# Layer 1's first chunk in three passes, the second fold on GpSimd, lookups one to a step

**Profiler page.** How to read it: one execution, slowest core, us unless ns; L and a number is a source line. 1 busy time by engine, 2 the same in 40 slices (tenths; PEclk the granted TensorE clock), 3 DMA queues, 4 the chain that set the end, 5 groups by cost and what they waited for, 6 DMA issues and landing times.

```text
span 1756.5 us, 27145 instructions
## 1 busy us (share of the span) xinstructions
PE 1695.7 (97%) x6935; PEld 1286.7 (73%) x6935; DVE 1545.1 (88%) x4029; ACT 1483.6 (84%) x5364; POOL 1350.1 (77%) x1086
## 2 busy tenths in 40 slices
PE   0899999999999999999999999999999999999998
PEld 0677777777777777777777777777777777777776
DVE  2699998999999899998989999899998889989995
ACT  2788988888888888888888898888988888888895
POOL 7588868987688976989679886898768997666650
PEclk9999999999999999999999999999999999999999
DMA  4312212212212212221221221221221221221100
GB/s 108 109 55 82 70 51 81 82 45 80 79 47 79 83 54 66 82 65 61 79 80 45 83 80 43 79 83 46 77 79 53 72 83 46 74 78 63 55 1 1
DMA packets 86943, 117.56 MB, mean 67 GB/s; under 512 B 14801, under 2 KB 37073, under 8 KB 86786
## 3 DMA queue, kind: packets, MB, share of 16 engines
q1 hardware_dynamic: 78594, 111.62, 19.6%
q0 software_dynamic: 8192, 4.21, 1.8%
HBM read 107.52 MB, written 8.26 MB: 66 GB/s over the span
## 4 chain that ended last, share of the span: by engine, by line
PE 75%; DVE 11%; issue 6%; ACT 4%; POOL 3%; DMA 0%; DVEq 0%; POOLq 0%; ACTq 0%
PE g_ps L731 21%; PE g_ps L732 21%; PE g_ps L733 21%; PE c_ps L716 10%; DVE run L555 7%; DVE run L563 3%; POOL emb L322 2%; ACT scaled L425 2%; ACT g_ps L434 1%; PE c_ps L709 1%; POOL z L343 1%; POOL scaled L336 0%; PE xt_ps L701 0%; POOL z_far L348 0%; DVE sum L539 0%
## 5 line engine op out<-in xcount | busy, mean ns | idle before, releaser
L425 ACT ACTIVATE scaled<-g_ps,emb 128x128 f32<-128x128 f32 x3072 | 892.2, 421 | 41.9 <-PE g_ps L733 41.2
L731 PE MATMUL g_ps<-w_hi,p_hi 128*128 128x512 f32 x2048 | 911.6, 445 | 10.5 <-DVE run L563 7.9
L733 PE MATMUL g_ps<-w_hi,p_lo 128*128 128x512 f32 x2048 | 802.0, 392 | 0.0
L732 PE MATMUL g_ps<-w_lo,p_hi 128*128 128x512 f32 x2048 | 801.4, 391 | 0.0
L434 ACT ACTIVATE g_ps<-g_ps,emb 128x128 f32<-128x128 f32 x2048 | 593.1, 388 | 161.8 <-PE g_ps L733 161.7
L555 DVE SCALAR_TENSOR_TENSOR run<-g_ps,emb,run 128x128 f32<-128x128 f32 x2048 | 575.9, 343 | 54.4 <-PE g_ps L733 18.4
L731 PEld LDWEIGHTS g_ps<-w_hi,p_hi 128*128 128x128 f32 x2048 | 384.7, 188 | 169.6 <-issue 57.7
L336 POOL TENSOR_TENSOR scaled<-scaled 128x512 f32<-128x512 f32 x256 | 337.2, 1317 | 206.5 <-ACT scaled L425 189.5
L732 PEld LDWEIGHTS g_ps<-w_lo,p_hi 128*128 128x128 f32 x2048 | 385.0, 188 | 129.8 <-issue 60.5
L733 PEld LDWEIGHTS g_ps<-w_hi,p_lo 128*128 128x128 f32 x2048 | 384.3, 188 | 83.5
L563 DVE TENSOR_TENSOR run<-g_ps,run 128x512 f32<-128x512 f32 x512 | 352.5, 688 | 96.5 <-ACT g_ps L434 74.6
(11 more groups left out here) (109 smaller groups left out, 428.1 us busy)
## 6 DMA issues: line engine op xcount, KB each, us to landing
z<-x_rows SPq DMA_DIRECT2D x252, 256.0 KB, 4.2
x_here<-x_rows SPq DMA_DIRECT2D x63, 256.0 KB, 2.9
z_far<-x_rows SPq DMA_DIRECT2D x63, 256.0 KB, 4.6
x_rows<-xt SPq DMA_DIRECT2D x126, 64.0 KB
emb<-tbl,ids_sb POOLq DMA_INDIRECT x256, 2.5
z<-W_top SPq DMA_DIRECT2D x2, 512.0 KB, 4.8
z<-w_a SPq DMA_DIRECT2D x1, 384.0 KB, 3.9
z<-w_b SPq DMA_DIRECT2D x1, 384.0 KB, 4.5
```

The source lines that it names most:

```text
L425: last = act.activation(scaled[:, step % SCALED_BUFS, (at * HPB + j) * N2:(at * HPB + j + 1) * N2], ring(step, slot)[:, j * N2:(j + 1) * N ...
L731: pe.matmul(to, hi, w_hi, start=True, stop=False)
L732: pe.matmul(to, hi, w_lo, start=False, stop=False)
L733: pe.matmul(to, lo, w_hi, start=False, stop=True).then_inc(ready, 1)
```

**Starting point.**

| what | value |
|---|---|
| median of 3 runs | 1758.82 us (1757.76 to 1759.66) |
| the profiled execution | 1758.33 us, span 1756.5 us |
| TensorE (PE) matmul | 1695.7 us, 97% of the span |
| VectorE (DVE) | 1545.1 us, 88% |
| ScalarE (ACT) | 1483.6 us, 84% |
| GpSimd (POOL) | 1350.1 us, 77% |
| granted TensorE clock | 1.00 |

**Computes.**

```
e = stack([tbl_f[ids[:, f]] for f in range(32)], axis=1)     # 1024 x 32 fields x 32
def cin(inputs, filters):                                    # filters 1024 x 128 and 4096 x 128
    x0 = prev = inputs
    for W in filters:
        z = einsum('bhd,bmd->bhmd', x0, prev).reshape(b, h * m, d)
        cur = relu(einsum('bpd,pn->bnd', z, W[0]))
        prev = cur; outs.append(cur)
    return sum(concatenate(outs, axis=1), axis=-1)           # 1024 x 256
h = concatenate([cin(e, (filter_0, filter_1)), dense_ctx], axis=1)
h = relu(h @ W_top1 + b_top1)
h = relu(h @ W_top2 + b_top2)
y = h @ W_top3
```

**Change tried.** The first full chunk of layer 1 (of groups 2 and later) is rounded to fp32r on ScalarE (`high`), its remainder is taken on VectorE (`low`), and TensorE multiplies three fp32r passes for it in place of one fp32 matmul. For groups 3 and later `high` is at slot -22 (slot 10), `low` at slot -19 (slot 13) and the matmuls at slot -16 (slot 16; before: -18, slot 14). The second fold of a group's runs goes from VectorE (slot 21) to GpSimd (second step of the period), but for the last group. Lookups go one to a step, with three buffers of `emb` in place of two; those of tile 1 begin one period earlier. Two small operations at the start split the chunk's weights.

```diff
+PASSES = 1
-LOOKUP_STEPS = (PER_TILE - 3) * STEPS
+EMB_BUFS = 3
+LAST_LOOKUP = (PER_TILE - 3) * STEPS - 1
+LOOKUPS = {}
+for tile in range(1, TILES):
+    for field in range(FIELDS):
+        at = (tile - 1) * PER_TILE * STEPS + LAST_LOOKUP - (FIELDS - 1 - field)
+        if tile == 1:
+            at = -STEPS + (LAST_LOOKUP + STEPS) * field // (FIELDS - 1)
+        LOOKUPS.setdefault(at, []).append((tile, field))
...
         elif n == 2:
             places, far, relu = [-9, -6, -3, 2, 4], (-8, -5), (6, 7, 9)
+            split = [(-18, -14)]
         else:
-            places, far, relu = [-18, -11, -4, 2, 4], (-8, -5), (6, 7, 9)
+            places, far, relu = [-16, -11, -4, 2, 4], (-8, -5), (6, 7, 9)
+            split = [(-22, -19)]
...
-JOIN_SLOT = [5, 21, 29]
+JOIN_SLOT = [5, None, 29]
+SECOND_FOLD_BLOCK = 1
...
+            def fold_runs(g):
+                runs = run[:, g % 2, :, :, :]
+                pool.wait_ge(runs_halved, g + 1)
+                pool.tensor_tensor(runs[:, :, 0, :], runs[:, :, 0, :], runs[:, :, 1, :], ALU.add)\
+                    .then_inc(layer2_ready, 1)
...
+                    if g >= 1 and c == SECOND_FOLD_BLOCK:
+                        fold_runs(g - 1)
...
+            def high(g, i):
+                act.wait_ge(z_ready, (g - 2) * FULL + i + 1)
+                if g > 2:
+                    act.wait_ge(chunk_done, (g - 1) * CHUNKS + i + 1)
+                act.activation(z_hi[:, i, :], chunk(g % 2, SPLIT[i]), ACT.Copy).then_inc(z_hi_ready, 1)
...
+            def low(g, i):
+                dve.wait_ge(z_hi_ready, (g - 2) * PASSES + i + 1)
+                dve.tensor_tensor(z_lo[:, i, :], chunk(g % 2, SPLIT[i]), z_hi[:, i, :].bitcast(F32), ALU.subtract)\
+                    .then_inc(z_lo_ready, 1)
...
+                    if g > 1 and i < PASSES:
+                        pe.wait_ge(z_lo_ready, (g - 2) * PASSES + i + 1)
+                        pe.matmul(c_ps[:, :], w0_hi[:, i, :], z_hi[:, i, :], start=(k == 0), stop=False)
+                        pe.matmul(c_ps[:, :], w0_hi[:, i, :], z_lo[:, i, :], start=False, stop=False)
+                        last = pe.matmul(c_ps[:, :], w0_lo[:, i, :], z_hi[:, i, :], start=False, stop=False)
```

More of the change, by code:

```diff
@@ L54, in layer1_slots @@
 def layer1_slots():
-    chunks, far_hi, far_lo, p_hi, p_lo, sum1 = {}, {}, {}, {}, {}, {}
+    chunks, far_hi, far_lo, p_hi, p_lo, sum1, z_hi, z_lo = {}, {}, {}, {}, {}, {}, {}, {}
     for n in range(1, GROUPS):
@@ L59, in layer1_slots @@
         if n == 1:
-            places, far, relu = [4, 6, 8, 10, 11], (6, 8), (13, 13, 14)
+            places, far, relu, split = [4, 6, 8, 10, 11], (6, 8), (13, 13, 14), []
         elif n == 2:
             places, far, relu = [-9, -6, -3, 2, 4], (-8, -5), (6, 7, 9)
+            split = [(-18, -14)]
         else:
-            places, far, relu = [-18, -11, -4, 2, 4], (-8, -5), (6, 7, 9)
+            places, far, relu = [-16, -11, -4, 2, 4], (-8, -5), (6, 7, 9)
+            split = [(-22, -19)]
         chunks.update((start + s, (n, k)) for k, s in enumerate(places))
@@ L67, in layer1_slots @@
             table[start + s] = n
-    return chunks, far_hi, far_lo, p_hi, p_lo, sum1
-CHUNKS_AT, FAR_HI_AT, FAR_LO_AT, P_HI_AT, P_LO_AT, SUM1_AT = layer1_slots()
+        for i, (hi, lo) in enumerate(split):
+            z_hi[start + hi], z_lo[start + lo] = (n, i), (n, i)
+    return chunks, far_hi, far_lo, p_hi, p_lo, sum1, z_hi, z_lo
+CHUNKS_AT, FAR_HI_AT, FAR_LO_AT, P_HI_AT, P_LO_AT, SUM1_AT, Z_HI_AT, Z_LO_AT = layer1_slots()
 XE_SLOT, T_SLOT, XT_SLOT = 13, 16, 18
-JOIN_SLOT = [5, 21, 29]
+JOIN_SLOT = [5, None, 29]
+SECOND_FOLD_BLOCK = 1
 Z1_GROUP, Z1_SLOT = PER_TILE - 2, 20
@@ L111, in dlrm_tower @@
         ids_sb = sb("ids_sb", [P, TILES, FIELDS], mybir.dt.int32)
-        emb = sb("emb", [P, 2, FIELDS, DIM])
+        emb = sb("emb", [P, EMB_BUFS, FIELDS, DIM])
         xe = sb("xe", [P, PER_TILE, FIELDS, STEPS])
@@ L116, in dlrm_tower @@
         z = sb("z", [P, 2, FULL, COLS])
+        z_hi = sb("z_hi", [P, PASSES, COLS], F32R)
+        z_lo = sb("z_lo", [P, PASSES, COLS], F32R)
+        w0_hi = sb("w0_hi", [P, PASSES, N1], F32R)
+        w0_lo = sb("w0_lo", [P, PASSES, N1], F32R)
         z_far = sb("z_far", [P, 2, COLS])
@@ L164, in dlrm_tower @@
         h1 = [z[:, 0, :, :],
-              emb[:, :, :, :].rearrange("p t f d -> p (t f d)").rearrange("p (o b) -> p o b", b=HALF)]
+              emb[:, 0:2, :, :].rearrange("p t f d -> p (t f d)").rearrange("p (o b) -> p o b", b=HALF)]
         h1_hi, h1_lo = ([w[:, a * 4 * HALF:(a + 1) * 4 * HALF].rearrange("p (o b) -> p o b", b=HALF) for a in range(2)]
@@ L185, in dlrm_tower @@
         ident_ready = sem("ident_ready")
-        gathered = sem("gathered")
+        gathered = [sem("gathered_even"), sem("gathered_odd")]
         w0_summed = sem("w0_summed")
@@ L203, in dlrm_tower @@
         z_ready = sem("z_ready")
+        z_hi_ready = sem("z_hi_ready")
+        z_lo_ready = sem("z_lo_ready")
+        w0_hi_ready = sem("w0_hi_ready")
+        w0_lo_ready = sem("w0_lo_ready")
         z_far_ready = sem("z_far_ready")
@@ L256, in scalar_of @@
             d, tile = step % DIM, step // DIM
-            return emb[:, tile % 2, slot * HPB + j, d:d + 1]
+            return emb[:, tile % EMB_BUFS, slot * HPB + j, d:d + 1]
         def ring(step, slot):
@@ L322, in gather @@
                 pool.indirect_dma_start(
-                    out=emb[:, tile % 2, field, :], out_offset=None, in_=tables[field],
+                    out=emb[:, tile % EMB_BUFS, field, :], out_offset=None, in_=tables[field],
                     in_offset=bass.IndirectOffsetOnAxis(ap=ids_sb[:, tile, field:field + 1].bitcast(U32), axis=0),
-                ).then_inc(gathered, 16)
+                ).then_inc(gathered[tile % 2], 16)
             def add_first(step):
@@ L357, in _ @@
                 gather(0, field)
-            pool.wait_ge(gathered, FIELDS * 16)
+            pool.wait_ge(gathered[0], FIELDS * 16)
             for groups in (slice(1, 2), slice(2, PER_TILE)):
@@ L362, in _ @@
             for g in range(-1, GROUPS):
-                tile, gt = max(g, 0) // PER_TILE, g % PER_TILE
-                more = g >= 0 and tile + 1 < TILES
                 for c in range(STEPS):
@@ L372, in _ @@
                             far_product(g + 2)
-                    if more and gt == 0 and c == 0:
-                        if tile == 0:
+                    if g >= 1 and c == SECOND_FOLD_BLOCK:
+                        fold_runs(g - 1)
+                    for tile, field in LOOKUPS.get(g * STEPS + c, []):
+                        if tile == 1 and field == 0:
                             pool.wait_ge(dense_t, 2)
@@ L378, in _ @@
                             pool.wait_ge(first_x_v, 3)
[L379 to L386, removed]
+                        if tile >= EMB_BUFS and field == 0:
+                            groups = (tile - EMB_BUFS + 1) * PER_TILE
+                            pool.wait_ge(ga_scaled, groups * STEPS * A_BANKS)
+                            pool.wait_ge(added, groups * STEPS * ACC_OPS)
+                        gather(tile, field)
                     if 0 <= step < ALL_STEPS:
@@ L392, in copy_xe @@
             def copy_xe(tile):
-                act.wait_ge(gathered, (tile + 1) * FIELDS * 16)
+                act.wait_ge(gathered[tile % 2], (tile // 2 + 1) * FIELDS * 16)
                 act.wait_ge(xt_made, tile * PER_TILE - 1)
                 for groups in (slice(0, 1), slice(1, PER_TILE)):
-                    rows = emb[:, tile % 2, :, :].rearrange("p f (g c) -> p g f c", c=STEPS)[:, groups, :, :]
+                    rows = emb[:, tile % EMB_BUFS, :, :].rearrange("p f (g c) -> p g f c", c=STEPS)[:, groups, :, :]
                     act.activation(xe[:, groups, :, :], rows, ACT.Copy).then_inc(xe_ready, 1)
@@ L449, in period @@
                         relu_high(P_HI_AT[at])
+                    if at in Z_HI_AT:
+                        high(*Z_HI_AT[at])
                     if at in FAR_HI_AT:
@@ L467, in _ @@
             act.wait_ge(w0_summed, 1)
+            act.activation(w0_hi[:, :, :], w0_sum[:, 0:PASSES, :], ACT.Copy).then_inc(w0_hi_ready, 1)
             act.activation(w0_far_part[:, :, :], w0_sum[:, FULL:FULL + 2, :], ACT.Copy).then_inc(w0_far_hi_ready, 1)
@@ L485, in copy_first @@
                     .then_inc(first_x_a, 1)
-            act.wait_ge(gathered, FIELDS * 16)
+            act.wait_ge(gathered[0], FIELDS * 16)
             copy_first(0)
@@ L572, in join @@
                     dve.wait_ge(runs_halved, g + 1)
+                    dve.wait_ge(layer2_ready, g)
                     dve.tensor_tensor(runs[:, :, 0, :], runs[:, :, 0, :], runs[:, :, 1, :], ALU.add)\
@@ L604, in period @@
                     at, block, slot = g * SLOTS + s, g * STEPS + s // BANKS, s % BANKS
+                    if at in Z_LO_AT:
+                        low(*Z_LO_AT[at])
                     if at in FAR_LO_AT:
@@ L632, in _ @@
```

(21 more changed lines are left out.)

**Predicted.** The prediction took TensorE to bound the steady groups. A new wait of 1.3 us less 0.18 us saved costs about 1.15 us a group, 70 us in 61 groups; 1758.8 + 70 gives 1829 us, range 1804 to 1845.

**After the run.** Slower: a run takes 12.1% more time than it did.

The changed kernel takes 1971.78 us (median of 4 runs, 1968.4 to 1972.82) beside 1758.85 us for the one before: 1.1208 times as long, 95% interval 1.1188 to 1.1227, or 213 us more. The forecast was 1829 us.

A forecast was written before the change was run, and what follows sets the result against it.

The forecast's parts named there:

- The place of the wait: At slot 16 TensorE must wait for VectorE's remainder, queued ahead of VectorE's slot 13; the wait returns in each period.
- The length of the wait: Remainder done near 1014.6 us, TensorE at its chunk at 1013.33: a wait of about 1.3 us a group.
- The fold, left out of the sum: Second fold to GpSimd, which has room: takes 0.68 us from VectorE, the remainder gives as much back; not on the chain.
- TensorE's clock: No clock term in the forecast for TensorE; an fp32r pass was taken at 0.23 us.
- The saving of 0.18 us a group by three passes: On TensorE, three fp32r passes of 0.23 us replace one fp32 chunk of 0.86 us, saving about 0.18 us a group.
- the 11 us estimated for the passes: The passes' saving of about 0.18 us a group on TensorE, taken over 62 groups.

**Why the prediction was right in its direction and wrong in its size.**

The main cause of the outcome, 1971.8 us where 1758.9 us had been: TensorE, which never had time to spare, waits once in each group for VectorE's remainder of the three-pass chunk, 164.0 us in all. That this wait and what hangs on it are the cause is shown by moving places only: with the remainder at VectorE's slot 21 and the first three chunks at TensorE's slots 27, 28 and 30, and all instructions kept, the wait was 5.3 us, the clock 1.00 and the time 1755.4 us.

- *The place of the wait: right.* The prediction had VectorE begin slot 4 as its bank ends and work through a full queue to the remainder, while TensorE has only eleven banks to do. VectorE reached the remainder 8.27 us after it began slot 4 (8.14 in the kernel before), and TensorE waited in nearly every group.
- *The length of the wait, 1.3 us forecast: the step that failed first.* It was 2.90 us in most periods. The prediction gave the remainder some 0.6 us, after an operation that took 0.68 us; that one reads an input from PSUM. The remainder has both inputs in SBUF and took 1.94 us in the median, because an addition on GpSimd of 1.27 us fell into it. This is 1.3 of the missing 1.6 us; the hand-over to TensorE (0.14 us in the chain of waits) and VectorE's queue (0.13 us) are the rest. With nothing but the second fold put back on VectorE, the remainder fell to 0.70 us and the time to 1871.8 us. Even where the remainder was short, in the changed kernel's last nine groups, the wait was 1.69 us in most, so 0.4 us of the error is there without GpSimd's addition. The Trainium skill, SBUF — State Buffer, section "Who interferes with whom", states that a VectorE instruction with two SBUF inputs contends with a GpSimd instruction that reads SBUF; the trace agrees (0.68 against 1.95 us). It also says that the order of issue decides which of the two blocks; here the remainder is recorded as starting 0.12 us before the addition, and yet it is the one that was stretched, while the addition kept its 1.27 us, so by the order of the recorded starts the trace does not agree.
- *The fold, left out of the sum because GpSimd has room for it: the wrong question.* GpSimd had the time, but the fold of 1.29 us, together with the lookup behind it, moved the next addition onto the remainder: without the fold, or without lookups (the last nine groups), most remainders took 0.7 to 0.8 us. With the chunk as one fp32 matmul again, the same fold with the same lookups made the kernel 1% faster (1741.5 us); together with the passes the fold cost 100 us. The prediction had no term for either.
- *TensorE's clock: a term that was missing.* The forecast kept all passes at 0.23 us. After most of the waits of 2.90 us, passes came every 0.43 us for some microseconds, at 1.2 GHz, and the period grew from 28.69 to 30.25 us. The mean granted clock of 0.966 means that 2 x 3.4% = 6.8% of 1966.6 us, 134 us, ran at half speed, and half of that, 67 us, was lost; by the periods it is 39 such stretches of 30.25 - 28.69 = 1.56 us, or 61 us. With the second fold on VectorE again, where most waits were 1.65 us, the clock was 0.990; with the chunk four slots later, where TensorE waited 1.25 us at a bank, it was 1.00; no run changed the clock alone. The Trainium skill, TensorE: Matmul & The Clock Gate, Part 1, says that TensorE left idle falls to 1.2 GHz; these rows show that level behind waits of 2.90 us, in three groups of four.
- *The saving of 0.18 us a group by three passes:* not to be seen in the changed kernel's time. With remainder and chunks moved, many periods were about 0.25 us shorter than with the fp32 matmul, but the kernel as a whole stayed 14 us slower than without the passes, since about every fourth period was longer.

The sum: 164 us of waiting and 61 to 67 us of half clock, less the 17 us that fold and lookups bring and the 11 us estimated for the passes, is 197 to 203 of the 213 us measured. The other 10 to 16 us are not assigned.

**What to carry to other kernels.**

An operation that is handed from one engine to another in mid-stream costs what its queue position says, and not only its length: add up what stands ahead of it on its own engine since that engine was last idle, and compare it with what the waiting engine has left to do. Moving work to an engine with free time also moves everything behind it in that queue, so ask which operations of the neighbour it will then meet; a VectorE operation with both inputs in SBUF is worth two prices, alone and beside GpSimd. When regular waits of TensorE of two to three microseconds are forecast, leave room in the range for a lower clock after them: here stretches at 1.2 GHz followed such waits.

**What the runs showed of the hardware.**

- A VectorE operation of 128x512 with both inputs in SBUF takes 0.68 us alone and 1.95 us when one GpSimd addition of 1.27 us falls into it, even where the addition is recorded as starting 0.1 us later (up to 2.15 us at the fold of the kernel before, where it starts 0.3 us later).
- GpSimd pays at other moments: an addition that began 1.53 us into a remainder of 1.95 us took 1.56 us in place of some 1.3, and in the kernel before a lookup that began 0.05 us into a fold of 0.68 us took 1.48 us, where most take 0.99.
- Waits of 2.90 us, one in some 30 us, with TensorE busy in between, were followed by stretches at 1.2 GHz in three groups of four (mean granted clock 0.966); with waits of 1.25 us, one in 27 us, the clock stayed at 1.00.
- Removing the longest wait of a queue can merely move it: with the chunk four slots later TensorE waited at the ring instead, 1.25 us, behind the same remainder.
